# Quadratic layer: f16 pairs in place of fp32r pairs for its rows and weights

## What was changed

The rows and weights of the quadratic layer are held as f16. The low part of a weight is multiplied by 256 before it is rounded to f16. For the product with it a third tile of rows, `HT_less`, holds the high part divided by 256, so that both scales cancel in PSUM. VectorE writes `HT_less` once in each block of layer 0's aggregation. The low part of the weights now takes two steps: VectorE subtracts into the raw float32 tile in place, and ScalarE scales and rounds it.

```diff
+LOWQ = 256.0
@@ stage_aggregate
-        HT_hi = net.HT_hi = net.take("HT_hi", [P, DC, net.N], F32R)
-        HT_lo = net.HT_lo = net.take("HT_lo", [P, DC, net.N], F32R)
+        HT_hi = net.HT_hi = net.take("HT_hi", [P, DC, net.N], F16)
+        HT_lo = net.HT_lo = net.take("HT_lo", [P, DC, net.N], F16)
+        HT_less = net.HT_less = net.take("HT_less", [P, DC, net.N], F16)
@@ turned_lo
-                    c.step(dve.tensor_tensor(pick(HT_lo), turned_tiles, pick(HT_hi).bitcast(F32), ALU.subtract))
+                    dve.tensor_scalar(pick(HT_less), pick(HT_hi), 1.0 / LOWQ, None, ALU.mult)
+                    c.step(dve.tensor_tensor(pick(HT_lo), turned_tiles, pick(HT_hi), ALU.subtract))
@@ stage_quadratic
-    whi = net.take("w2hi", [P, 2, DC, 2 * D], F32R)
-    wlo = net.take("w2lo", [P, 2, DC, 2 * D], F32R)
+    whi = net.take("w2hi", [P, 2, DC, 2 * D], F16)
+    wlo = net.take("w2lo", [P, 2, DC, 2 * D], F16)
...
-    first_hi = net.take("w1hi", [P, DC, C1], F32R)
-    first_lo = net.take("w1lo", [P, DC, C1], F32R)
+    first_hi = net.take("w1hi", [P, DC, C1], F16)
+    first_lo = net.take("w1lo", [P, DC, C1], F16)
@@ scalar
             act.activation(first_hi[:], first_raw[:], ACT.Copy).then_inc(f_hi, 1)
+            act.wait_ge(f_less, 1)
+            act.activation(first_lo[:], first_raw[:], ACT.Copy, scale=LOWQ).then_inc(f_lo, 1)
...
+            def split_lo(q, par):
+                act.wait_ge(less_ready, q + 1)
+                act.activation(wlo[:, par].rearrange("p c (k f) -> p c k f", k=2), raw[:, par], ACT.Copy, scale=LOWQ)\
+                    .then_inc(lo_ready, 1)
             split(0, 0, True)
             split(1, 1, True)
+            split_lo(0, 0)
+            split_lo(1, 1)
...
                     split(qq * 2 + par, par, False)
+                    split_lo(qq * 2 + par, par)
@@ vector (the same edit at three places)
-            dve.tensor_tensor(first_lo[:], first_raw[:], first_hi[:].bitcast(F32), ALU.subtract).then_inc(f_lo, 1)
+            dve.tensor_tensor(first_raw[:], first_raw[:], first_hi[:], ALU.subtract).then_inc(f_less, 1)
...
-                dve.tensor_tensor(wlo[:, par].rearrange("p c (k f) -> p c k f", k=2), raw[:, par],
-                                  whi[:, par].rearrange("p c (k f) -> p c k f", k=2).bitcast(F32),
-                                  ALU.subtract).then_inc(lo_ready, 1)
+                dve.tensor_tensor(raw[:, par], raw[:, par], whi[:, par].rearrange("p c (k f) -> p c k f", k=2),
+                                  ALU.subtract).then_inc(less_ready, 1)
@@ tensor
-                    for a, w in ((HT_hi, first_hi), (HT_hi, first_lo), (HT_lo, first_hi)):
+                    for a, w in ((HT_hi, first_hi), (HT_less, first_lo), (HT_lo, first_hi)):
...
-                        for a, w in ((HT_hi, whi), (HT_hi, wlo), (HT_lo, whi)):
+                        for a, w in ((HT_hi, whi), (HT_less, wlo), (HT_lo, whi)):
```

More of the change, by code:

```diff
@@ L921, in stage_quadratic @@
         (w1_in, wb_in, wb, wb_sb, f_hi, f_lo, zeroed, hi_ready, lo_ready, nodes, node_done, nb_done, mm, chain,
-         v_in, ones_ready, rep, vec, vec_done) = sems(
-            ctx, nc, "q", "w1 wb wbm wbs fhi flo zero hi lo nodes noded nbd mm chain vin ones rep vec vecd")
+         v_in, ones_ready, rep, vec, vec_done, f_less, less_ready) = sems(
+            ctx, nc, "q", "w1 wb wbm wbs fhi flo zero hi lo nodes noded nbd mm chain vin ones rep vec vecd fless less")
         blk = ctx.enter_context(nc.Block())
-        HT_hi, HT_lo = net.HT_hi, net.HT_lo
+        HT_hi, HT_lo, HT_less = net.HT_hi, net.HT_lo, net.HT_less
         w2v = w2.rearrange("(q k) (c p) f -> q p c k f", k=2, p=P)
```

## What the kernel has to compute

```python
def _L1_gnn_ref(h, adj, W1, W2, b):
    node = h @ W1                                # [N, 32]
    hw = jnp.einsum('nc,kcf->nkf', h, W2)        # [N, 32, 256]
    x = jnp.einsum('nk,nkf->nf', node, hw)
    x = adj @ x
    x = x + node @ b
    return jax.nn.relu(x)
# x = _layernorm(x + _L1_gnn_ref(x, adj, W1, W2, b))
```

## Where the time went without the edit

| | |
|---|---|
| median of three runs | 2418.73 us |
| the profiled execution's own time | 2419.07 us |
| its span | 2417.3 us |
| TensorE matmul busy, whole span | 2282.1 us (94%) |
| TensorE weight loads busy, whole span | 2022.1 us (84%) |
| VectorE busy, whole span | 1834.5 us (76%) |
| ScalarE busy, whole span | 968.3 us (40%) |
| mean granted TensorE clock | 0.978 of full speed |
| `hi` times `whi`, `hi` times `wlo`, `lo` times `whi` in the quadratic stage | 3 x 1024 matmuls of 128x512 |
| VectorE's weighted sums there | 1024 of 480 ns |

### Its profile

The page is one execution under the profiler, slowest core; times in us unless marked ns, Lnnn a source line. Parts: engine busy times, 40 slices in busy tenths (PEclk is TensorE's granted clock), DMA queues, the critical chain, the costliest instruction groups (busy, mean ns, idle before and its releaser), DMA issues. The chain is left out here.

```text
span 2417.3 us, 50255 instructions
## 1 busy us (share of the span) xinstructions
PE 2282.1 (94%) x18445; PEld 2022.1 (84%) x18445; DVE 1834.5 (76%) x3874; ACT 968.3 (40%) x1078; POOL 262.6 (11%) x102
## 2 busy tenths in 40 slices
PE   8999998999999999999999999799995779999997
PEld 7888887888888888888788888688884779998987
DVE  5888887466666666666676767588886899999998
ACT  4444443200000000000555555300004999999994
POOL 0000000000000000000011111100000015454633
PEclk9999999999999999999999999899997999999998
DMA  5788875100000000100556565332333012120310
GB/s 184 250 252 249 255 245 171 37 9 19 9 11 16 9 18 9 44 0 0 187 182 210 182 209 182 97 98 89 100 102 117 10 54 72 53 88 31 106 37 19
DMA packets 240703, 242.42 MB, mean 100 GB/s; under 512 B 11878, under 2 KB 238504, under 8 KB 240552
## 3 DMA queue, kind: packets, MB, share of 16 engines
q1 hardware_dynamic: 240552, 240.47, 31.8%
HBM read 206.80 MB, written 33.62 MB: 99 GB/s over the span
## 5 line engine op out<-in xcount | busy, mean ns | idle before, releaser
L839 PE MATMUL ps<-S,hi 128*128 128x512 f32 x1984 | 703.9, 398 | 9.5 <-DVE lo L604 9.5
L1000 DVE SCALAR_TENSOR_TENSOR acc<-ps,node,acc 128x256 f32<-128x256 f32 x1024 | 444.3, 480 | 238.5 <-PE ps L1065 205.9
L841 PE MATMUL ps<-S,lo 128*128 128x256 f32 x2048 | 570.8, 281 | 0.0
L1485 PE MATMUL ps<-V,m_pos 128*128 128x130 f16 x4096 | 489.5, 220 | 65.6 <-DVE m_neg L1319 53.6
L1268 ACT ACTIVATE step<-s_bc,s_less 128x1024 int8<-128x1024 f32 x473 | 495.2, 1134 | 11.3 <-DVE m_neg L1319 11.2
L1487 PE MATMUL ps<-V,m_neg 128*128 128x130 f16 x4096 | 489.0, 221 | 0.0
L1485 PEld LDWEIGHTS ps<-V,m_pos 128*128 128x128 fp8e5 x4096 | 400.7, 98 | 78.4 <-DVE m_neg L1319 77.1
L839 PEld LDWEIGHTS ps<-S,hi 128*128 128x128 f32 x1984 | 374.2, 189 | 94.0 <-issue 5.9
L1065 PE MATMUL ps<-w2hi,HT_lo 128*128 128x512 f32 x1024 | 398.4, 389 | 0.0
L1065 PE MATMUL ps<-w2lo,HT_hi 128*128 128x512 f32 x1024 | 398.4, 389 | 0.0
L1065 PE MATMUL ps<-w2hi,HT_hi 128*128 128x512 f32 x1024 | 398.3, 389 | 0.0
(11 more groups left out here) (161 smaller groups left out, 1882.4 us busy)
## 6 DMA issues: line engine op xcount, KB each, us to landing
raw<-in_adj_t SPq DMA_DIRECT2D x256, 512.0 KB, 4.5
mask<-m SPq DMA_DIRECT2D x128, 128.0 KB, 2.9
raw<-mask SPq DMA_DIRECT2D x128, 128.0 KB, 2.0
M<-mask SPq DMA_DIRECT2D x32, 512.0 KB, 4.2
x<-xn SPq DMA_DIRECT2D x48, 256.0 KB, 5.2
w2raw<-in_w SPq DMA_DIRECT2D x32, 256.0 KB, 2.9
xr<-x SPq DMA_DIRECT2D x32, 256.0 KB, 4.3
s_bc<-s_rows SPq DMA_DIRECT2D x16, 512.0 KB, 4.1
```

Source lines behind the costliest of these rows:

```text
L839: pe.matmul(ps[:, bank, :], hi[:, k % RING, j, part], S[:, jt, :], start=go, stop=False)
L841: last = pe.matmul(ps[:, bank, 0:D], lo[:, k % RING, j, part], S[:, jt, 0:D], start=False, stop=False)
L1000: dve.scalar_tensor_tensor(acc[:, n], ps[:, n % 8, k * D:(k + 1) * D], node[:, n, ds(2 * q + k, 1)], acc[:, n], ALU.mult, ALU.add).then_in ...
L1485: pe.matmul(ps[:, t, 0:W2], m_pos[:, slot, t // 2, j, part].bitcast(F8), V[:, h, jt, 0].rearrange("p q f -> p (q f)"), start=go, stop=stop)
```

## A guess before measuring

TensorE was taken to set the pace in the pairs of W2. The terms, 2418.7 - 29 - 2 + 0.7 + 1, were summed to 2389 us and rounded to 2388 us, with a range of 2379 to 2398 us.

## Measured

Change in run time: -1.4%.

| | before | after |
|---|---|---|
| median, us | 2418.40 (2417.69 to 2418.82, 4 runs) | 2384.35 (2384.20 to 2385.22, 4 runs) |
| span of the profiled execution, us | 2417.3 | 2382.5 |
| pairs of W2, first to last matmul start, us | 696.1 | 662.8 |
| node part, first to last matmul start, us | 28.0 | 26.6 |

The ratio is 0.9855, with a 95% interval of 0.9844 to 0.9867: the changed kernel is 34 us faster.

A forecast was written before the change was run, and what follows sets the result against it.

The forecast's parts named there:

- That TensorE bounds the pairs of W2, and would go on to: Pairs of W2, 696.8 us: TensorE has no gap at full clock; VectorE's 458 us still fit into 668 us.
- That the surplus is per matmul: Pairs of W2: each fp32r matmul carries some 13.5 ns beyond its 512 columns' 213.3 ns; matmul and column counts stay.
- Its size, "from 13.5 to 4.6 ns or a little less": Pairs of W2: time beyond the columns falls so, one matmul takes about 217.5 ns, and 3072 save about 29 us.
- The node part (the layer's first 192 matmuls) 2 us shorter, and its start 0.7 us later: Node part, 28.4 us: same surplus saves about 2 us; first matmul waits 0.7 us longer for the weights' low part.
- About 1 us lost in layer 0's aggregation: Layer 0's aggregation: VectorE's extra operation per block, perhaps 0.3 us, adds 5 us, of which about 1 shows.
- The way to the other side, that the surplus belongs to the columns and not to the type, 2424 us: Pairs of W2: rate stays 226.8 ns, added steps delay TensorE; slower by over 0.2% was given a chance of 0.03.

## Review

### Why the prediction was right

The prediction gave 2388 us, with a range of 2379 to 2398, and 2384.35 us were measured. The main cause of the 34 us is the type of the operands in the quadratic layer. In that layer an fp32r matmul with its weight load costs 13.3 ns beyond its columns, with 256, 288 or 512 of them, and an f16 matmul 2.5 ns. TensorE sets the pace in the pairs of W2, so 3072 matmuls at 215.8 ns in place of 226.7 ns make 33.3 us. With the types alone changed, and none of the added steps, the kernel took 2384.19 us; with the added steps alone and fp32r kept, it took 2420.97 us beside 2419.23 us before. The terms of the prediction's sum make 2389.4 us, which it rounded to 2388. Of the 34.8 us between the two profiled executions, 1.0 us is no more than scatter behind the last matmul of the pairs.

Point by point:

- **That TensorE bounds the pairs of W2, and would go on to**: right. It has no gap from the first to the last matmul, 662.8 us, at granted clock 1.00 before and after (2.4 GHz), and VectorE is busy for 457 us of them.
- **That the surplus is per matmul**: right. Cutting the fp32r matmuls of 512 columns in two added 13.3 ns for each new one (2460.97 us), and cutting the f16 ones added 2.5 ns for each (2393.34 us). A dearer column would have moved neither.
- **Its size, "from 13.5 to 4.6 ns or a little less"**: this is the term that was mis-sized. It fell from 13.3 to 2.5 ns, and the saving was 33.3 us where 29 were predicted. The 13.5 ns came from dividing a window by the number of matmuls; from start to start it is 226.7 ns and not 226.8. The 4.6 ns were read from matmuls of f16 data in another stage, which have 257 columns and bf16 weights; over a longer stretch (96 matmuls in 10.91 us, the last 0.27 us long, from the line `1728.55 10.91 PE L848 MATMUL ps<-V,scaled_mask 128*128 128x257 f16 x96`) they are 112.0 ns apart, 4.9 ns beyond the columns' 107.1. With 256 columns and f16 on both sides it is 2.5 ns. Whether the odd column or the other type of weights makes up the difference was not tried. The rate of one shape was carried to another.
- **The node part (the layer's first 192 matmuls) 2 us shorter, and its start 0.7 us later**: right in direction, 1.3 us shorter. It starts 0.84 us later, as its low weights now take VectorE's 0.76 us and then ScalarE's 0.68 us. From its first matmul's start to its last's it takes 26.6 in place of 28.0 us, so the pairs start 0.5 us earlier. The mean granted clock is 0.90 there in place of 0.93: TensorE idled until 429.37 us and was granted 0.50 (1.2 GHz) until past 434 us, where before, with TensorE idle until 428.53 us, it had reached 0.82 in the stretch from 431 to 434 us. At the half clock the matmuls start 240 ns apart with either type, so nothing is saved there. With the types alone changed the part started at 428.50 us and took 25.8 us: the longer way to the first matmul cost 1.7 us in all, 0.9 us of it through the clock. The windows in which the clock is read, first of the kernel before, then of the changed one (the clock is the third number from the end):

```profile
431.00:434.00 3.00, 3.00 (x18) 2.62 (x16) 0.91 (x2) 0.00 (x0) 0.00 (x0) 0.82 0.83 243
431.00:434.00 3.00, 3.00 (x14) 1.91 (x13) 1.84 (x3) 2.32 (x3) 0.00 (x0) 0.50 0.04 4
```

- **About 1 us lost in layer 0's aggregation**: it was less. The operation takes 0.30 us, as estimated, and in the last block it delays the subtraction behind it by 0.21 us, but the last subtraction starts at the same time as before to 0.01 us.
- **The way to the other side, that the surplus belongs to the columns and not to the type, 2424 us**: it did not come about. With the same 512 columns the step fell from 226.7 to 215.8 ns by the type alone, and the two runs with halved matmuls show that the surplus goes with the number of matmuls.

What the prediction did not ask is what carries the surplus. The weight load is the obvious suspect, since its record falls from 188 to 98 ns. Its length does not seem to be the reason: with fp32r weights of 64 columns the load is recorded with 134 ns, and the matmuls were 230.0 ns apart, not closer, though that run halved the output rows too. Whether the price belongs to the matmul or to its load, and to which of the two operands' types, was not separated: every run that changed types changed both operands of a product together, and every matmul had a load of its own. And the surplus does not simply add up over mixed types: with one product of three in fp32r, two thirds of the saving should have stayed, and the kernel took 2417.38 us, as long as with all three in fp32r. With the same matmuls sorted so that the type changes half as often, it took 2410.97 us, so the change of type between neighbours costs time. What in the fp32r matmul costs the 13.3 ns is not settled by these runs.

### What to carry to other kernels

Where TensorE has no gap, look at the distance between starts and take off the columns: what is left is a price per matmul with its weight load, which here depended on the type, and a saving is that difference times the number of matmuls. Take the price from matmuls of the same types on both sides, since the nearest other shape was off by a factor of two here. Change all products that alternate in one stream: a third left in the old type cost the whole gain, and grouping the matmuls by type won back only some 9 us of the 34.

### What the runs showed of the hardware that was not expected

- A change from fp32r to f16 between neighbouring matmuls costs time of its own, some 20 ns for a step to fp32r and back (678.3 ns for three matmuls of 512 columns, where the surpluses alone make 658). With half as many changes, six matmuls took 1344 ns, where the surpluses alone make 1317: 27 ns for the one change that was left. In the trace, the f16 weights behind an fp32r matmul start loading only 0.01 us ahead of their matmul.
- fp32r weights of 64 columns are recorded with a shorter load than those of 128 (134 against 188 ns), and yet the matmuls of 512 columns come 3 ns further apart (230.0 against 226.7 ns).
- fp32r loads recorded with 192 ns kept up with matmuls 120.0 ns apart.
